# Two input loads (x of sequences 2 and 3) issued ahead of the W2 load on the same queue

**Trace summary.** The page is one execution under the profiler, slowest core; times in us unless marked ns, Lnnn a source line. Parts: engine busy times, 40 slices in busy tenths (PEclk is TensorE's granted clock), DMA queues, the critical chain, the costliest instruction groups (busy, mean ns, idle before and its releaser), DMA issues.

```text
span 88.6 us, 2653 instructions; the slowest of 8 cores (87.7 to 88.6 us)
## 1 busy us (share of the span) xinstructions
PE 78.2 (88%) x1053; PEld 56.5 (64%) x1053; DVE 71.0 (80%) x257; ACT 61.4 (69%) x120; POOL 39.1 (44%) x102
## 2 busy tenths in 40 slices
PE   4997869999998676989999999999999999999820
PEld 1336657898794433555585557566769899889510
DVE  4478797999999996996990869769778999879960
ACT  6385489668575979988989999896651864257410
POOL 4630218003333068899699676999800311000030
PEclk9999999999999999999999999999999999999996
DMA  1889200000000000000000000000000000000042
GB/s 52 157 212 279 99 4 7 0 0 0 0 11 0 0 0 0 4 0 7 0 7 0 0 0 7 0 0 11 0 0 7 0 0 0 0 7 0 0 138 98
DMA packets 1964, 2.46 MB, mean 28 GB/s; under 512 B 224, under 2 KB 1600, under 8 KB 1952
## 3 DMA queue, kind: packets, MB, share of 16 engines
q1 hardware_dynamic: 1952, 2.29, 9.5%
HBM read 1.77 MB, written 0.52 MB: 26 GB/s over the span
## 4 chain that ended last, share of the span: by engine, by line
PE 37%; DVE 28%; POOL 13%; ACT 8%; DMA 6%; SPq 3%; issue 2%
PE ps L533 18%; PE ps L299 16%; DMA x_sb<-inputs 6%; POOL G L522 6%; DVE hl L249 5%; POOL G_last L522 5%; ACT G L499 4%; DVE ql L441 2%; ACT G_last L499 2%; POOL ff_rs L119 2%; DVE ff_zg L238 2%; DVE ff_zs_sb L239 2%; DVE ff_zs_sb L242 2%; DVE ff_bn L84 2%; PE ps L322 1%
## 5 line engine op out<-in xcount | busy, mean ns | idle before, releaser
L499 ACT ACTIVATE G<-ps 128x1024 f32<-128x1024 f32 x16 | 16.0, 1036 | 1.6 <-PE ps L533 1.6
L119 POOL TENSOR_TENSOR ff_rs<-ff_ve,neg_half 128x2 f32<-128x2 f32 x8 | 6.1, 761 | 16.5 <-DVE ff_ve L92 16.4
L290 POOL TENSOR_TENSOR x_sb<-x_sb,y_sb 128x256 f32<-128x256 f32 x5 | 3.6, 725 | 21.1 <-ACT y_sb L278 21.1
L522 POOL TENSOR_SCALAR_AFFINE_SELECT G<-G 128x256 f32<-128x256 f32 x32 | 11.9, 406 | 2.1 <-ACT G L499 2.1
L522 POOL TENSOR_SCALAR_AFFINE_SELECT G_last<-G_last 128x256 f32<-128x256 f32 x32 | 11.9, 407 | 0.8 <-ACT G_last L499 0.8
L275 ACT ACTIVATE hh<-ps 128x512 f16<-128x512 f32 x16 | 9.3, 599 | 2.3 <-PE ps L299 2.0
L249 DVE SCALAR_TENSOR_TENSOR hl<-ps,hh 128x512 f16<-128x512 f32 x16 | 10.6, 683 | 0.2
L533 PE MATMUL ps<-G,vf 128*32 128x256 f32 x128 | 10.1, 385 | 0.5 <-POOL G L522 0.3
L299 PE MATMUL ps<-w2h,hh 128*128 128x155 f16 x64 | 10.1, 231 | 0.0
L299 PE MATMUL ps<-w2l,hh 128*128 128x155 f16 x64 | 10.1, 232 | 0.0
L499 ACT ACTIVATE G_last<-ps 128x1024 f32<-128x1024 f32 x8 | 7.8, 1036 | 1.0 <-PE ps L533 0.9
(11 more groups left out here) (135 smaller groups left out, 217.2 us busy)
## 6 DMA issues: line engine op xcount, KB each, us to landing
x_sb<-inputs SPq DMA_DIRECT2D x4, 128.0 KB, 4.4
out_x<-x_sb SPq DMA_DIRECT2D x4, 128.0 KB, 2.2
aw_in<-inputs SPq DMA_DIRECT2D x1, 384.0 KB, 5.6
second_in<-inputs SPq DMA_DIRECT2D x1, 320.0 KB, 5.8
stack_in<-inputs SPq DMA_DIRECT2D x1, 192.0 KB, 4.2
first_in<-inputs SPq DMA_DIRECT2D x1, 144.0 KB, 3.3
first_in<-inputs SPq DMA_DIRECT2D x1, 128.0 KB, 3.9
stack_in<-inputs SPq DMA_DIRECT2D x1, 48.0 KB, 5.2
```

The costliest lines, as they stand in the source:

```text
L119: e.tensor_tensor(self.rs[:, s, :], self.ve[:, s, :], self.m.neg_half[:, :], ALU.pow).then_inc(self.rstd, 1)
L290: e.tensor_tensor(xs, xs, self.y_sb[:, s, :], ALU.add).then_inc(self.done_pool, 1)
L499: e.activation(self.squared(b, part, pair), self.score_pair(b, part, pair), ACT.Square, bias=1.0, scale=0.25 / (WS * WS)).then_inc(self.sq ...
L522: last = e.affine_select(out=g[:, k:k + 2, :], in_=g[:, k:k + 2, :], compare_op=ALU.is_ge, fill=0.0, base=0, pattern=[[0, 2], [1, P]], cha ...
```

**Timings so far.**

| what | before |
|---|---|
| median of 3 runs (each run) | 90.09 us (90.66, 89.71, 90.09) |
| the profiled execution's own time | 90.35 us |
| span of its slowest core (core 6) | 88.6 us |
| busy share, core 6 | PE 88%, DVE 80%, ACT 69%, POOL 44% |
| granted TensorE clock, the cores | 0.984 to 0.999 of full speed |

**Task.**

```python
def _mole(x, W, b, A, Bm, Rw):                 # 3 experts of rank 8
    gates = softmax(einsum('bsd,de->bse', x, Rw), axis=-1)
    base = einsum('bsd,dh->bsh', x, W) + b
    z = einsum('bsd,edr->ebsr', x, A)
    zg = z * transpose(gates, (2, 0, 1))[..., None]
    return base + (1/8) * einsum('ebsr,erh->bsh', zg, Bm)
def ffn(x):                                    # 128 -> 512 -> 128
    h = relu(_mole(x, W1, b1, A1, B1, R1))
    return _mole(h, W2, b2, A2, B2, R2)
# x: (32, 256, 128) f32; attention: 16 heads, causal, 2nd-order Taylor feature map
x = x + 0.5 * ffn(layernorm(x))
x = x + attention(layernorm(x))
x = x + 0.5 * ffn(layernorm(x))
```

**Change tried.** The load of W2 is issued behind the loads of x of sequences 2 and 3 and no longer ahead of them. No byte, no engine's order and no wait is changed.

```diff
             sp.dma_start(stack1_in[:, :], stack1).then_inc(stack1_there, 16)
-            sp.dma_start(second_in[:, :, :], second).then_inc(second_there, 16)
             load_x(2)
             load_x(3)
+            sp.dma_start(second_in[:, :, :], second).then_inc(second_there, 16)
             sp.dma_start(stack2_in[:, :], stack2).then_inc(stack2_there, 16)
             sp.dma_start(aw_in[:, :], attention).then_inc(att_there, 16)
```

**After the run.** Run time stayed within half a per cent, down by 0.46%.

With the change the kernel took 89.9 us (median of 20 runs, 89.55 to 90.14), the kernel before 90.3 us (median of 20 runs, 89.71 to 90.66). The ratio is 0.9954, with a 95% interval of 0.9942 to 0.9967: 0.42 us faster (0.0046 x 90.3), 0.3 to 0.5. The 90.09 us that the prediction started from was the median of three of those 20 runs. Left out of every comparison is one execution of the kernel with both x loads last, of 100.27 us, in which cores 0 to 3 ran at a granted clock of 0.83 to 0.89.

What follows compares the result with a forecast made beforehand. The prediction took the slowest core as the bound, its chain waiting for x of sequence 2: 0.2 us gained in the profiled execution, 0.3 expected with other executions, so 90.09 - 0.3 = 89.8 us, range 89.1 to 90.3.

Steps and rivals of the forecast that it cites:

- The forecast that x lands before VectorE needs it: Core 6, sequence 2: x, issued at about 3.1 us, should land before 8.46, so VectorE's 0.77 us wait goes whole.
- The forecast that nothing downstream takes the gain back: Behind sequence 2's statistics: TensorE and VectorE nearly full, no other load waited for; TensorE's idle 0.84 us absorbs the 0.77.
- The forecast that W2 is not missed: ScalarE's read of W2: landing estimated at 9.6 us, read at 10.2 us after the change, so no wait.
- the strongest way to the other side: W2 lands at 10.6 us or more; ScalarE waits ahead of gate transposes' copies and hidden evictions; time about 90.5 us.
- The size: Whole-kernel gain expected from removing VectorE's wait for x of sequence 2: 0.3 us, from 90.09 to 89.8 us.
- the 0.77 us of the slowest core: Core 6: VectorE's idle time from 8.46 us until x of sequence 2 is there, predicted to go whole.
- The first, 0.2 us: Profiled execution: core 6 falls from 88.6 to about 87.8 us, core 7 sets the end at about 88.4; gain 0.2 us.
- The second term: Other executions: a core may be slow because of this very wait, making the expected gain a bit larger, 0.3 us.

**Why the prediction was right.**

**The main cause.** VectorE works through one fixed order and waited for x of sequence 2, whose load was queued behind W2's 320 KB. In the kernel before seven of the eight cores waited so, by 0.14 to 0.85 us, 0.36 us in the mean of all eight; with x ahead of W2 none does. With the loads left in their old order and only this wait taken away (the statistics of sequence 2 read from an x that was already there), the kernel took 89.86 us against 90.3 us, a ratio of 0.9954, the same as the change's own 0.9954.

**The forecast that x lands before VectorE needs it** held: the mean start of the statistics over the cores went from 8.99 to 8.68 us, and none waited, the earliest starting at 8.49 us. The Trainium skill (DMA: Bandwidth & Descriptors, section on queues, rings and completion order) states that each DMA engine takes the descriptors of one queue in ring order. The landings here agree: with x queued behind the attention weights as well, x of sequence 2 was waited for until 9.78 to 10.50 us, depending on the core, against 9.30 us at the latest before.

**The forecast that nothing downstream takes the gain back** held: the rest of the span behind the statistics was 79.20 us on average before and 79.25 after. The other direction shows it too: with both x loads issued last of all, the statistics started 1.14 us later on average, the mean span grew by 1.26 us, and the time by 1.40 us (1.1 to 1.7).

**The forecast that W2 is not missed** held on seven cores. It was put at 9.6 us; on the slowest core it was there at 9.7 us and read at 10.60. On core 2 it came only at about 10.3 us and ScalarE waited some 0.07 us, which its idle time right behind took up (0.26 us there, 0.33 on the others). The price of the strongest way to the other side, however, was set too high. The prediction gave about 90.5 us if W2 landed at 10.6 us or later. With W2 as the last of all loads, ScalarE began reading it at 10.24 to 11.23 us, up to 0.66 us behind a wait, and the time was 89.84 us. On the core that waited longest, ScalarE's idle 0.33 us right behind, and 0.53 us ahead of a later operation, took the delay.

**The size** was forecast as 0.3 us and measured as 0.42 (0.3 to 0.5). The reason for less than the 0.77 us of the slowest core was right: cores differ in how long they wait. The forecast added two terms. The first, 0.2 us, was for the profiled execution alone, where core 6 was to fall to 87.8 us and core 7 to set the end at 88.4. No run can repeat that execution: in the profiled one of the changed kernel core 6 took 88.2 us and core 7 88.1, as the VectorE operation ahead of core 6's statistics itself began 0.48 us later (8.52 against 8.04). The second term, 0.1 us for other executions, in which a core can be the slowest because of this very wait, was too small: with the first term it had to make 0.42. A small part of this is that the waits were read 0.08 us too short. They were counted from the recorded end of the operation ahead, but unhindered statistics start 0.08 us before it. So core 7 could win 0.14 us and not 0.06, and the mean wait of the eight cores was 0.36 us and not 0.28.

Over 16 executions of the kernel before and 20 of the changed one, the mean span of the cores fell from 88.23 to 87.91 us, by 0.32, and the mean of the slowest from 88.59 to 88.14, by 0.45. So 0.32 us is the wait itself, averaged over the cores; the other 0.13 us is that the slowest core lies closer to the mean (0.23 us above it, not 0.36). With only the wait taken away, 11 executions had a mean span of 87.90 us, the same as with the change, and the slowest core 0.27 us above it. With the wait made longer, three executions had it 0.49 us above. That the narrowing comes from the same wait fits these, and the starts of the statistics, spread over 0.77 us before (8.53 to 9.30) and over 0.45 us after (8.49 to 8.94), but 0.27 against 0.36 is too near the noise of 11 and 16 executions (0.05 us each) to count as shown.

**The closeness of the time** is in part luck. The forecast of 89.8 us started from 90.09 us, the median of three runs, which 20 runs put at 90.3. That start was 0.2 us too low and the gain 0.1 us too small, and the two partly cancel against the measured 89.9.

**What to carry to other kernels.**

Order the loads of one queue by the time at which an engine with a fixed order first needs each, not by the order in which the computation speaks of them. A load that is read late, and right before idle time of its reader, can go last: W2 did, at no cost that shows. Where the time is that of the slowest of several cores, take the expected gain from the mean of the wait over all cores, and add something if the wait may also be what spreads them. The wait of the slowest core in one profile is too much, and core numbers don't carry over: in 16 executions of the kernel before, each of the eight cores was the slowest, or level with it, at least once.

**What was not expected of the hardware.**

With x of sequences 2 and 3 loaded last, TensorE of core 6 sat idle for 2.07 us, and its granted clock then fell for some 3 us. The stretches of core 6 in that run (stretch, length; busy time and count of PE, PEld, DVE, ACT, POOL; granted clock, DMA share, GB/s):

```profile
10.00:13.00 3.00, 0.93 (x9) 0.59 (x8) 2.36 (x16) 1.65 (x3) 0.92 (x3) 1.00 0.02 6
13.00:15.00 2.00, 2.00 (x12) 1.59 (x13) 1.90 (x8) 1.41 (x4) 0.33 (x1) 0.50 0.01 4
15.00:17.00 2.00, 2.00 (x16) 1.68 (x14) 1.42 (x4) 1.56 (x4) 1.45 (x3) 0.64 0.00 0
17.00:19.00 2.00, 2.00 (x36) 2.00 (x34) 1.55 (x6) 1.94 (x6) 0.00 (x0) 1.00 0.03 8
```

A clock of 0.50 is the lower of the two levels, 1.2 GHz; from 17 us on it is 2.4 GHz again. The other seven cores of that execution, whose TensorE idled 1.13 to 1.74 us at the same place, kept 1.00 from 13 to 19 us. What the fall cost does not stand out: behind the statistics the span of core 6 had 79.60 us left, against 79.37 us on the same core before, and the cores of the kernel before differ among themselves there by 0.5 us (78.90 to 79.43). That the idle time brought the clock down fits the eight cores, but it rests on one core of one execution. With the 0.84 us of idle time in the kernel before, core 6 kept 1.00 from 10 to 19 us.
